# Variances in 8 partitions, later waits for stores and loads, and two moved copies in a two-layer transformer kernel

### What is the reference?

```python
x = L0_attn_embedded
mod = (_silu(L0_c) @ L0_wmod).reshape(1, 6, 1, -1)      # shift, scale, gate for each half
h = _layernorm(x) * (1 + ca) + sa
x = x + ga * _L0_attn_ref(h, ...)    # 16 heads of 8, softmax, then triu mask; layer norm of embedded + z
h = _layernorm(x) * (1 + cb) + sb
x = x + gb * _L0_ffn_ref(h, ...)     # rms norm, causal attention with rope, rms norm, 8 experts, top 2
...                                  # layer 1: mod from L1_c
x = x + ga * _L1_attn_ref(h, ...)    # causal attention, 16 heads of 8
x = x + gb * _L1_ffn_ref(h, ...)     # twice: windowed attention with rotary tables, layer norm, gated feed-forward
```

### Which lines change?

The variances of token block j of 128 (of the four in a chunk) go to 8 partitions of each chunk's 32, in 128 columns, by accumulating matmuls; square root and reciprocal take 128x128 values. The last two pieces of a projection get a buffer of their own (`tail`), their stores are waited for in the attention, the last low piece is computed by DVE, and chunks come in the order 0, 1, 3, 2. Rope tables, late weights and the local layers' weights are issued by SyncE inside a norm or the modulation. One memset moves from the first stage to the modulation. The last z of an attention is stored by two queues. The first unit's maxima are copied by ScalarE and negated right behind the last of them, and the opening uses the PSUM banks in another order.

```diff
@@ load_inputs
-            nc.vector.memset(k_rows[2][64 + PROD:64 + ROWS, :, :], 1.0)
@@ modulation(..., loads, landed, spare)
+        @block.sync
+        def _(sp):
+            for to, source in loads:
+                sp.dma_start(to, source).then_inc(landed, 16)
...
+            nc.vector.memset(spare, 1.0)
             dve.wait_ge(mod_full, 1)
@@ norm(..., loads=(), landed=None)
-    centring, mean_rows, first_rows = averages[:, 0:P], averages[:, P:P + 32], averages[:, 2 * P:3 * P]
+    centring = averages[:, 0:P]
+    mean_rows = [averages[:, P + 32 * j:P + 32 * (j + 1)] for j in range(4)]
+    pick_rows = [averages[:, (2 + j) * P:(3 + j) * P] for j in range(4)]
...
-        std, inv, eps_col = sb("std", [P, BANK]), sb("inv", [P, BANK]), sb("eps", [P, 1])
+        std, inv, eps_col = sb("std", [P, P]), sb("inv", [P, P]), sb("eps", [P, 1])
...
+        @block.sync
+        def _(sp):
+            for to, source in loads:
+                sp.dma_start(to, source).then_inc(landed, 16)
...
-            for c in range(NC):
-                last = nc.tensor.matmul(var[32 * c:32 * c + 32, :], mean_rows, square[:, chunk(c)], start=True, stop=True)
+            for j in range(4):
+                for c in range(NC):
+                    at = c * BANK + j * P
+                    last = nc.tensor.matmul(var[32 * c:32 * c + 32, :], mean_rows[j], square[:, at:at + P], start=j == 0, stop=j == 3,
+                                            skip_group_check=True)
...
-            for c in range(NC):
-                rows = slice(32 * c, 32 * c + 32)
-                nc.tensor.matmul(spread[c], first_rows[rows, :], inv[rows, :], start=True, stop=True).then_inc(spread_full, 1)
+            for j in range(4):
+                for c in range(NC):
+                    rows = slice(32 * c, 32 * c + 32)
+                    m = nc.tensor.matmul(spread[c][:, j * P:(j + 1) * P], pick_rows[j][rows, :], inv[rows, :], start=True, stop=True)
+                    if j == 3:
+                        m.then_inc(spread_full, 1)
@@ project(..., tail, late_stored, ...)
-        work = [(c, i) for c in range(NC) for i in (1, 0)]
+        work = [(c, i) for c in (0, 1, 3, 2) for i in (1, 0)]
+        early = len(work) - 2
+        by_dve = (early + 1,)
+        pieces_of = lambda n: piece[:, n % NB] if n < early else tail[:, n - early]
...
-                if n >= NB:
+                if NB <= n < early:
                     dve.wait_ge(stored[n % NB], stores_before(n))
...
+                    if n == 0:
+                        dve.wait_ge(rope[4], 16)
...
+            for n in by_dve:
+                dve.wait_ge(high_done, n + 1)
+                nc.vector.tensor_tensor(pieces_of(n)[:, 1, :], full[:, n % NB, :], pieces_of(n)[:, 0, :], ALU.subtract).then_inc(last_low, 1)
...
+                landed = stored[n % NB] if n < early else late_stored
@@ Plan
-        self.bank = [(4, 5, 6, 0, 1, 2, 3)[e % 7] if e < self.opening else 4 + (e - self.opening) % NRING ...]
+        self.bank = [(e - self.opening) % 7 if e < self.opening else 4 + (e - self.opening) % NRING ...]
@@ attention(..., late_stored, stores, ...): sync
             load_k_part(plan.units[0][0], 0, 0, 0, 2 * BANK, k_begun)
+            sp.wait_ge(late_stored, stores)
             load_k(0)
...
-                for j in range(4):
+                for j in range(4 if u < NU - 1 else 3):
...
-                for a in range(2):
+                for a in range(2 if u < NU - 1 else 0):
@@ attention: vector
-                    if before < NU - 1:
+                    if 0 < before < NU - 1:
@@ attention: scalar
+            take_rises(sum(e < plan.turn_at[0] for e in plan.rises))
+            act.wait_ge(ring_full, plan.turn_at[0] + 1)
+            nc.scalar.activation(max_rows[0][:, :], ring[plan.turn_at[0]][0:32, 0:P], ACT.Copy).then_inc(first_turned, 1)
             take_rises(sum(e < plan.opening for e in plan.rises))
...
             take_z(NU - 1)
+            g, c = units[NU - 1]
+            act.wait_ge(z_free, NU)
+            ...    # two dma_start of den and one of z_T, by act
@@ forward
-        with nc.Block() as block:
-            @block.scalar
-            def _(act):
-                for n, b in late.items():
-                    act.dma_start(full(b), a[n]).then_inc(late_in, 16)
...
-            with nc.Block() as block:
-                @block.sync
-                def _(sp):
-                    sp.dma_start(angle[:, :, :], a["rope"]).then_inc(rope_in, 16)
-                    sp.wait_ge(rope_in, 16)
...
+            norm(nc, psum, "ln0b", ..., loads=[(angle[:, :, :], a["rope"])], landed=rope_in)
@@ constants
-    c["averages"][:, P:P + 32] = 1.0 / P
-    c["averages"][0::32, 2 * P:] = 1
+    for j in range(4):
+        c["averages"][:, P + 32 * j + 8 * j:P + 32 * j + 8 * (j + 1)] = 1.0 / P
+        c["averages"][8 * j::32, (2 + j) * P:(3 + j) * P] = 1
```

More of the change, by code:

```diff
@@ L139, in _, with modulation @@
             sp.wait_ge(stored, 16 * NC)
-def modulation(nc, psum, layers, mod, gamma, beta, gated):
+def modulation(nc, psum, layers, mod, gamma, beta, gated, loads, landed, spare):
     NL = len(layers)
@@ L185, in _, with norm @@
             nc.vector.tensor_tensor(gated[:, 1:2], beta, mod[:, 0, 0, 2:3], ALU.mult)
-def norm(nc, psum, name, src_T, out_T, averages, eps, scale, shift=None, add_to=None):
+def norm(nc, psum, name, src_T, out_T, averages, eps, scale, shift=None, add_to=None, loads=(), landed=None):
     centred = shift is not None
-    centring, mean_rows, first_rows = averages[:, 0:P], averages[:, P:P + 32], averages[:, 2 * P:3 * P]
+    centring = averages[:, 0:P]
+    mean_rows = [averages[:, P + 32 * j:P + 32 * (j + 1)] for j in range(4)]
+    pick_rows = [averages[:, (2 + j) * P:(3 + j) * P] for j in range(4)]
     with ExitStack() as ctx:
@@ L198, in norm @@
         centre = sb("centre", [P, S]) if centred else src_T
-        std, inv, eps_col = sb("std", [P, BANK]), sb("inv", [P, BANK]), sb("eps", [P, 1])
+        std, inv, eps_col = sb("std", [P, P]), sb("inv", [P, P]), sb("eps", [P, 1])
         less_mean = [bank(psum, c) for c in range(NC)]
-        var, spread = bank(psum, NC), [bank(psum, NC + c) for c in range(NC)]
+        var, spread = bank(psum, NC)[:, 0:P], [bank(psum, NC + c) for c in range(NC)]
         sem = lambda n: ctx.enter_context(nc.semaphore(f"{name}_{n}"))
@@ L259, in _, with project @@
                     nc.vector.scalar_tensor_tensor(add_to[:, chunk(c)], to, shift, add_to[:, chunk(c)], ALU.add, ALU.add)
-def project(nc, psum, name, h_T, wq, wk, q_dram, k_dram, bias=None, rope=None):
+def project(nc, psum, name, h_T, wq, wk, q_dram, k_dram, tail, late_stored, bias=None, rope=None):
     NB = 3
@@ L280, in project @@
         low_done = sem("low_done")
+        last_low = sem("last_low")
         step_done = sem("step_done")
@@ L286, in project, with wait_low @@
         block = ctx.enter_context(nc.Block())
-        work = [(c, i) for c in range(NC) for i in (1, 0)]
-        stores_before = lambda n: 16 * sum(2 if i else 1 for m, (c, i) in enumerate(work) if m < n and m % NB == n % NB)
+        work = [(c, i) for c in (0, 1, 3, 2) for i in (1, 0)]
+        early = len(work) - 2
+        by_dve = (early + 1,)
+        pieces_of = lambda n: piece[:, n % NB] if n < early else tail[:, n - early]
+        stores_before = lambda n: 16 * sum(2 if i else 1 for m, (c, i) in enumerate(work[:early]) if m < n and m % NB == n % NB)
+        def wait_low(engine, n):
+            if n in by_dve:
+                engine.wait_ge(last_low, by_dve.index(n) + 1)
+            else:
+                engine.wait_ge(low_done, sum(m not in by_dve for m in range(n + 1)))
         @block.tensor
@@ L302, in high @@
                 dve.wait_ge(full_done if rope else raw_free, n + 1)
-                if n >= NB:
+                if NB <= n < early:
                     dve.wait_ge(stored[n % NB], stores_before(n))
-                nc.vector.tensor_scalar(piece[:, n % NB, 0, :].bitcast(I32), full[:, n % NB, :].bitcast(I32), HIGH, None,
+                nc.vector.tensor_scalar(pieces_of(n)[:, 0, :].bitcast(I32), full[:, n % NB, :].bitcast(I32), HIGH, None,
                                         ALU.bitwise_and).then_inc(high_done, 1)
@@ L311, in _ @@
                 if n >= NB:
-                    dve.wait_ge(low_done, n - NB + 1)
+                    wait_low(dve, n - NB)
                     dve.wait_ge(step_done, 1)
                 if rope:
+                    if n == 0:
+                        dve.wait_ge(rope[4], 16)
                     nc.vector.tensor_tensor(to, ps[0][:, :], rope[2][:, chunk(c)], ALU.mult).then_inc(turn_done, 1)
@@ L336, in _ @@
             for n in range(len(work)):
+                if n in by_dve:
+                    continue
                 pool.wait_ge(high_done, n + 1)
-                nc.gpsimd.tensor_tensor(piece[:, n % NB, 1, :], full[:, n % NB, :], piece[:, n % NB, 0, :], ALU.subtract).then_inc(low_done, 1)
```

(73 more changed lines are left out.)

### What does the profiler show before the change?

The page is one execution under the profiler, slowest core; times in us unless marked ns, Lnnn a source line. Parts: engine busy times, 40 slices in busy tenths (PEclk is TensorE's granted clock), DMA queues, the critical chain, the costliest instruction groups (busy, mean ns, idle before and its releaser), DMA issues. The chain is left out here.

```text
span 2533.3 us, 41305 instructions
## 1 busy us (share of the span) xinstructions
PE 2193.3 (87%) x14544; PEld 998.6 (39%) x14544; DVE 1763.0 (70%) x3989; ACT 1529.7 (60%) x2361; POOL 363.6 (14%) x562
## 2 busy tenths in 40 slices
PE   4799999999995389999977995799999778979797
PEld 2434434444332143333433442433334334734473
DVE  4788888888843588887844554788878476438544
ACT  1188888888892038887751221388877544934592
POOL 2100100111000100011120001000111234304330
PEclk7599999999997659999997997599999888989898
DMA  4510200000000251010100002510101034604550
GB/s 149 115 31 9 32 12 8 13 7 13 3 5 2 108 80 27 13 29 18 32 13 0 0 0 101 87 27 13 30 18 30 15 124 160 208 9 150 165 185 17
DMA packets 79654, 130.30 MB, mean 51 GB/s; under 512 B 16688, under 2 KB 38960, under 8 KB 78128
## 3 DMA queue, kind: packets, MB, share of 16 engines
q1 hardware_dynamic: 76160, 117.63, 17.9%
q10 hardware_dynamic: 3312, 10.33, 1.4%
HBM read 53.13 MB, written 15.20 MB: 27 GB/s over the span
## 5 line engine op out<-in xcount | busy, mean ns | idle before, releaser
L868 ACT ACTIVATE att_probs<-psum 128x1024 f32<-128x1024 f32 (+3 forms) x1152 | 1036.1, 957 | 213.4 <-PE psum L927 210.9
L810 DVE TENSOR_REDUCE att_part_max<-psum 128x1 f32<-128x512 f32 x1280 | 816.9, 683 | 109.2 <-PE psum L909 106.9
L909 PE MATMUL psum<-k_rows,att_q_rows 64*128 64x512 f32 (+3 forms) x2304 | 712.5, 487 | 30.7 <-DMA k_rows<-k_pieces 10.8
L909 PEld LDWEIGHTS psum<-k_rows,att_q_rows 64*128 64x128 f32 x2304 | 341.4, 196 | 567.5 <-DVE att_part_max L810 239.6
L927 PE MATMUL psum<-att_q_rows,k_rows 64*128 64x512 f32 (+3 forms) x2304 | 456.1, 408 | 29.4 <-ACT att_probs L868 12.5
L952 PE MATMUL psum<-att_probs,v_aug 128*9 128x512 f32 (+3 forms) x3712 | 426.6, 532 | 3.7 <-POOL att_probs L732 2.3
L927 PEld LDWEIGHTS psum<-att_q_rows,k_rows 64*128 64x128 f32 x2304 | 239.7, 187 | 158.9 <-ACT att_probs L868 139.5
L854 ACT ACTIVATE att_rise<-psum 128x512 f32<-128x512 f32 x256 | 153.2, 600 | 241.3 <-PE psum L909 206.1
L807 DVE CUSTOM_DVE_ANT_0 att_masked<-psum,mask_max_sb 128x128 bf16<-128x128 f32 (+3 forms) x512 | 233.6, 484 | 35.7 <-PE psum L909 32.5
L796 DVE CUSTOM_DVE_ANT_0 att_rise<-psum,att_rise 128x512 f32<-128x512 f32 x256 | 175.2, 691 | 73.2 <-PE psum L909 48.2
L732 POOL TENSOR_SCALAR_AFFINE_SELECT att_probs<-att_probs 128x256 f32<-128x256 f32 x256 | 103.0, 408 | 731.1 <-ACT att_probs L868 728.4
(11 more groups left out here) (257 smaller groups left out, 2154.6 us busy)
## 6 DMA issues: line engine op xcount, KB each, us to landing
lproj_swapped<-lproj_other SPq DMA_DIRECT2D x128, 128.0 KB, 2.1
latt_k<-local_k_T SPq DMA_DIRECT2D x32, 384.0 KB, 3.0
k_rows<-k_pieces SPq DMA_DIRECT2D x36, 320.0 KB, 11.2
att_q_rows<-q_pieces SPq DMA_DIRECT2D x168, 64.0 KB
lproj_table<-in_tables SPq DMA_DIRECT2D x16, 512.0 KB, 4.2
latt_q<-local_q_T SPq DMA_DIRECT2D x32, 256.0 KB, 2.4
latt_v_seen<-local_v_tok SPq DMA_DIRECT2D x64, 128.0 KB, 2.4
latt_v_seen<-local_v_tok SPq DMA_DIRECT2D x32, 256.0 KB, 2.3
```

The costliest lines, as they stand in the source:

```text
L810: nc.vector.tensor_reduce(column, ring[e][:, 0:w], AX.X, ALU.max).then_inc(ring_free, 1)
L868: nc.scalar.activation(probs[s % NPROBS][:, pr, :, at:BANK], st[pr][:, :, at:BANK], ACT.Exp, scale=scale).then_inc(st_free, 1)
L909: nc.tensor.matmul(ring[e][:, 0:w], q_rows[u % NQ][rows, pr, qt * P:(qt + 1) * P].bitcast(F32R), k_rows[b][rows, pr, keys + kc * BANK:keys ...
```

### How long did it take before?

| what | value |
|---|---|
| median of three runs | 2534.18 us (2530.25 to 2537.48) |
| the profiled execution | 2535.02 us, its span 2533.3 us |
| TensorE matmul busy | 2193.3 us (87%) |
| DVE busy | 1763.0 us (70%) |
| ScalarE busy | 1529.7 us (60%) |
| mean granted TensorE clock | 0.907 of full |
| first stage: copies into x_T | 17.05 to 19.53 us, after a 4.33 us memset on DVE that ends at 17.04 |
| late weights: eleven DMA issues on ScalarE's queue | 19.82 to 25.14 us |
| rope tables: their DMA issue | 847.62 us |

### What did the forecast say?

The prediction took the kernel as a chain of stages with barriers between, so a serial stage's saving comes off the end. Terms 18 + 9 + 8 + 9 + 5 + 5 + 1.5, about 56 us, gave 2478 us, range 2464 to 2494.

### Faster or slower?

The kernel now needs 2.4% less time.

The changed kernel takes 2472.28 us (median of four runs, 2468.67 to 2473.31), against 2533.51 us for the kernel before on the same chip: a ratio of 0.9756, 95% interval 0.9742 to 0.9771, so 58 to 65 us less. The forecast was 2478 us, 2464 to 2494.

The account below looks back on a forecast made before the run.

Parts of the forecast that it names:

- the norms: Nine norms: shorter reciprocal and square root, less an allowance for more matmuls, save 2.0 us each, 18 in all.
- the attentions: Three attentions: 5 us saved by the new bank order at the first scores, 5 by storing the last z on two queues.
- the matmuls: In each norm, two matmul groups become four times as many instructions of a quarter of the columns; 0.9 us allowed for both.
- The moved loads: Modulation begins 9 us earlier, rope tables' load hides for 8 us, loads ahead of the second layer save 1.5 us.
- The projections: Three projections: without the last two stores' landing and the wait for a free buffer, 3 us each, 9 in all.
- each opening: Attention's first scores waited 2.85 us for DVE's last maxima; the new bank order saves about 1.7, 5 over three.
- each last z: End of each attention: the last z's six issues go on two queues, saving 1.7 us each, 5 over three.
- little changes inside the attentions: Inside the attentions, which fill most of the span, little changes; no size given.
- The other side: Norms' sixteen small accumulating matmuls lose overlap, 8 us more each; attentions give back the rest; about 2550 us; slower 0.02.

### Why the prediction held, and which of its steps missed

The forecast of 56 us less met 61. Two of its terms missed by much, in opposite directions: the norms gave about 9 us more than their 18, the attentions about 4 less than their 10. That the sum came so near is in part luck.

**The main cause is the norm's quarter-size variances.** Put alone into the kernel before they took 27 us off (23 to 31), of 61 in all; taken out of the changed kernel, they cost 30 us, give or take 7. In each of nine norms the other engines wait for a square root and a reciprocal in a row. With 128 columns instead of 512 the reciprocal takes 0.95 us instead of 3.35 and the square root 0.37 instead of 0.69: 2.72 us a norm, 24.5 in all. The forecast said 2.0 a norm and 18 in all: it had the two instructions nearly right (2.5 and 0.4 us, where 2.40 and 0.32 were measured) and then took 0.9 us off for the matmuls, which are four times as many. That is the step that missed: with only the matmuls cut the kernel took 2537.9 us against 2536.2, a ratio of 1.0007 (0.9998 to 1.0017), so at most 4 us more where the forecast had 8.

Why the cut costs so little can be read in the spreading group, the matmuls that spread the reciprocals over 128 partitions. Forms by line: duration of one in ns (least, median, most), first and last start; before, then after.

```profile
L226 PE MATMUL psum<-ln0b_inv,averages_sb x8: 1056/1136/1218, 828.1 to 829.2; 32*128 32x512 f32 x8
```

```profile
L242 PEld LDWEIGHTS psum<-ln0b_inv,averages_sb x32: 181/187/187, 807.8 to 808.6; 32*128 32x128 f32 x32
L242 PE MATMUL psum<-ln0b_inv,averages_sb x32: 270/270/372, 807.8 to 808.7; 32*128 32x128 f32 x32
```

The durations overlap, so the starts tell more. In the group after, four matmuls, one for each group of 32 rows, begin within 0.02 us of one another, and the next four 0.11 us later. In the trace before, the same norm's matmuls on the whole array, 512 columns each, begin 0.43 us apart at full clock, which is 0.11 us for each 128 columns: four row groups at once take no longer than one matmul on the whole array, and their 32 weight loads, of up to 187 ns each, lie within the same 1.17 us. The forecast counted instructions where it should have counted columns for each group of rows. The Trainium skill's page "TensorEngine Tiling (Array Packing)", Key Properties, says that different tiles can execute their weight loads and matmuls in parallel; the trace agrees, with the starts of four matmuls within 0.02 us.

**The clock gave some more.** Time stretches of the spreading group, with the granted clock as a share of full after the five engines' busy times; the layer norm ahead of rope before; then, after, the first norm, the layer norm ahead of rope and the rms norm behind it:

```profile
828.14:830.20 2.06, 2.06 (x8) 0.52 (x8) 0.00 (x0) 0.00 (x0) 0.00 (x0) 0.50 0.00 0
```

```profile
34.25:36.20 1.95, 1.95 (x32) 1.65 (x32) 0.00 (x0) 0.00 (x0) 0.00 (x0) 0.55 0.03 8
807.83:809.00 1.17, 1.17 (x32) 0.98 (x32) 0.00 (x0) 0.00 (x0) 0.00 (x0) 1.00 0.00 0
818.56:820.65 2.09, 2.09 (x32) 1.79 (x32) 0.00 (x0) 0.00 (x0) 0.00 (x0) 0.50 0.00 0
```

Before, TensorE had paused 4.26 us in this layer norm for the square root and reciprocal and ran the group at 0.50, 1.2 GHz. After, it had paused 1.54 us and ran it at full clock, 2.4 GHz, which saves 0.92 us. The shorter pause is not all of it. Before, all nine groups ran at 0.50, after pauses of 4.26 or 5.54 us. After, three of nine ran at 1.00, three at 0.50 and three between. The rms norm's pause was 1.54 us too, yet its group ran at 0.50; there TensorE had paused 6.08 us ahead of the variance matmuls and ran those at 0.50 as well. Over the nine norms the group's time fell from 18.8 to 14.6 us in the changed kernel's trace, and to 15.9 in the trace of the norm alone. For the norm alone the sum is then 24.5 and 2.9, 27.4 us, against the 27 measured.

**The moved loads**, the late weights and a memset into the modulation, the rope tables two norms ahead and the local weights into a norm, were forecast at 9, 8 and 1.5 us. With these moves alone the kernel took 2513.52 us against 2536.2, 23 us less (19 to 27). The changed kernel's trace shows 9.4 at the start, 8.1 for the rope load and 1.8 for the local weights, and no wait for any of these loads later. The step held, its 18.5 just below the interval.

**The projections** were forecast at 9 us, for stores that are waited for later and pieces that wait for no buffer. Their stages shrank by 8.7 in the traces. With the wait for the last stores put back into the changed kernel it took 2478.37 us, 4 us above its ratio with overlapping intervals, and the stages grew by 7.9. The attentions' waits for the first q or k that they load back were 1.2 us shorter in all then. The forecast had no term for such a giving back; whether it is one stays open, since the first of these waits differs by 3 us between kernels with the same code.

**The attentions** were forecast at 10 us: 1.7 for each opening (the part that finds the first rows' maxima), by another order of the PSUM banks, and 1.7 for each last z (the last piece of an attention's output), by stores on two queues. These are the terms that missed on the other side. The traces show 1.4, 0.9 and 0.8 for the openings, and 1.1, 0.6 and 1.1 for the last z, 5.9 in all; with the attention put back as before the changed kernel took 2480.01 us, 4 us above its ratio, give or take 5. In the first opening TensorE waited 2.85 us before the scores, which began at 129.57, and still waits 1.80, until 115.65: the forecast took it that the new order of banks would leave 1.1. DVE's last reductions of the opening, in the timelines before and after:

```profile
125.81 3.66 DVE L810 TENSOR_REDUCE att_part_max<-psum 128x1 f32<-128x512 f32 x6
112.92 3.67 DVE L853 TENSOR_REDUCE att_part_max<-psum 128x1 f32<-128x512 f32 x6
```

The six end 0.60 us apart. Before, the scores begin 0.10 us after the last of them; after, 0.25 us after the fourth, which ends at 115.40. So two reductions no longer have to be waited for, 1.2 us, where 1.7 would be nearly three; by the kernel's code the opening has one more tile behind them, and ScalarE reads that. The first maxima are no rival for this wait: the trace has the packets of their store end at 111.29, 4.4 us ahead of the scores. At the last z the queue of SyncE still issues three stores in 2.2 us before they can land. That little changes inside the attentions held: from first scores to last z the three took 1387.7 us before and 1388.0 after.

**The other side**, about 2550 us, was a loss of the matmuls' overlap, 8 us more a norm; the cut alone cost 4.3 us at most over all nine. Its 2550 is these 72 us alone on top of 2478: what it said the attentions would give back has no share in the sum.

By themselves the norm and the loads gave 27 and 23 us; the remaining 11 or so are left, by subtraction, for the projections and the attentions, where times alone resolve each only to about 5 us.

### What carries over to other kernels?

Where all engines wait for one element-wise instruction on a few values copied over many partitions, lay the values across partitions instead. Here a quarter of the columns took the reciprocal from 3.35 to 0.95 us, and cutting the matmuls that gather and spread into four times as many, 128 columns each, left their groups at 1.08 and 2.09 us against 1.07 and 2.09, since four groups of rows or columns of the array work side by side. A shorter pause of TensorE may also let the next matmuls run at the higher clock, as in three of the nine norms here in full. When a wait is moved into the next stage, look at what that stage waits for first, and compare several executions before a difference of some us there is called a cost.

### What did the runs show that was not expected?

The wait of the first attention for its first q was 9.5 us in the trace before, 9.6 with the moved loads alone, 12.6 with the cut of the matmuls alone and 12.9 with the norm alone, four kernels that share the code of that stage. Where the last stores are waited for in the attention it was 13.4 in the changed kernel, 13.9 with the attention's other edits undone and 10.7 with the norm of before; in the changed kernel with that wait put back into the projection it was 12.9. What sets it was not tried.
